# An attention block with two score pipelines: other queues and order for the first stacks, a doubled scratch, and products of ones

### What does this kernel compute?

```python
mod = (_silu(c) @ wmod).reshape(8, 6, 1, -1)
sa, ca, ga, sb, cb, gb = (mod[:, i] for i in range(6))     # ga, gb: sign kept, size at least 0.25
h = _layernorm(x) * (1 + ca) + sa
x = x + ga * attn(h, Wq, Wk, Wv, Wo)       # 16 heads of 16 dims, causal softmax, scale 1/sqrt(8)
h = _layernorm(x) * (1 + cb) + sb
xr, xk = (mu * h + (1 - mu) * h_prev for mu in (mu_r, mu_k))    # h_prev: the token before
x = x + gb * sigmoid(xr @ W_r.T) * (relu(xk @ W_k.T) ** 2 @ W_v.T)
```

### What does the change do?

Six things change. The slots of K0 and Q1 are exchanged (K0 now second, Q1 third), with the saves and the first load of each batch moved to fit. The scratch has two halves, used by even and odd batches, so a save waits for loads of two batches before. The first stacks' 24 DMAs are shared otherwise: SP now issues the queries' and some of the keys' (17), ScalarE the other seven, and ScalarE's middle part of Q1 stands ahead of its high part of K1. On VectorE the SiLU goes ahead of the first statistics, and the second batch's statistics ahead of K1's remainder. On GpSimd the memset of `v_ones` goes ahead of the low parts and the second `inverse_std` between the low parts of Q1 and K1. And a new function `keep_busy` issues products of a row of ones with itself, whose results nobody reads: eight before the condition products, six after them, twelve after the last piece of the last output projection.

```diff
@@ -39,26 +39,26 @@
 OT_AT = 47
 
 PE_AT = {
-    "HT": (-45,), "Q0": (-41, -39), "Q1": (-31, -29), "K0": (-23, -22), "K1": (-10, -9),
+    "HT": (-45,), "Q0": (-41, -39), "K0": (-31, -29), "Q1": (-23, -22), "K1": (-10, -9),
     "V0": (10, 13), "V1": (34, 37), "OB0": (63,), "OB1": (89,), "WO": (93, 94, 97, 98),
     "H2T": (110,), "KT": (117, 118), "R": (123, 125), "KV": (127, 129),
 }
 ACT_AT = {
-    "HT": -44, "Q0": -38, "Q0_mid": -36, "Q1": -28, "Q1_mid": -26, "K0": -21, "K0_mid": -19,
+    "HT": -44, "Q0": -38, "Q0_mid": -36, "K0": -28, "K0_mid": -26, "Q1": -21, "Q1_mid": -19,
     "K1": -8, "K1_mid": -6, "V0": 14, "V1": 38, "OB0": 64, "OB1": 90, "H2T": 111,
     "half_k": 112, "half_r": 114, "KT": 119, "R": 126,
 }
 DVE_AT = {
     "stats_a": -56, "stats_b": -55, "aggr": -54, "norm_a": -50, "norm_b": -49,
-    "Q0": -37, "Q1": -27, "K0": -20, "K1": -7, "x1": 99, "stats1_a": 100, "stats1_b": 101,
+    "Q0": -37, "K0": -27, "Q1": -20, "K1": -7, "x1": 99, "stats1_a": 100, "stats1_b": 101,
     "aggr1": 102, "norm1_a": 105, "norm1_b": 106, "mix_k": 114, "mix_r": 116, "KV": 130,
 }
 POOL_AT = {
-    "std": -53, "Q0": -35, "Q1": -25, "K0": -18, "K1": -5, "wo": 58, "wv": 84, "std1": 103,
-    "square": 120, "y": 131,
+    "std": -53, "std1": 103,
+    "Q0": -35, "K0": -25, "Q1": -18, "K1": -5, "wo": 58, "wv": 84, "square": 120, "y": 131,
 }
 SP_AT = {
-    "x": -92, "save_Q0": -28, "save_Q1": -16, "save_K0": -16, "stack_0": -11, "save_K1": -4, "stack_1": 0,
+    "x": -92, "save_Q0": -29, "save_K0": -22, "save_Q1": -16, "stack_0": -12, "save_K1": -4, "stack_1": 0,
     "stack_2": 12, "stack_3": 24, "x_res": 56, "store": 134,
 }
 
@@ -193,7 +193,7 @@
         po_bank = ctx.enter_context(nc.psum_tensor("po", [P, N], F32))
         spare = [ctx.enter_context(nc.psum_tensor(f"spare{i}", [P, N], F32)) for i in range(2)]
 
-        scratch = nc.dram_tensor("stacks_dram", [2, 2, len(Q_PARTS), 2, HD, GH, N], BF16).ap()
+        scratch = nc.dram_tensor("stacks_dram", [2, 2, 2, len(Q_PARTS), 2, HD, GH, N], BF16).ap()
 
         st_ready = sem("st_ready")
         st_read = sem("st_read")
@@ -259,15 +259,16 @@
         def bank_of(u, b):
             return START_BANK[u] if at_start(u, b) else spare[spare_no[u, b] % 2]
 
-        def first_stack(eng, g, i, seen):
+        def first_stack(eng, g, i, which_parts):
 
             u, stack, which = (("Q0", q_stack, Q_PARTS), ("K0", k_stack, K_PARTS))[i]
-            for part, done in enumerate((hi_done[u], mid_done[u], lo_done[u])):
-                eng.wait_ge(done, 1)
+            seen = (s_first_q, s_first_k)[i][g]
+            for part in which_parts:
+                eng.wait_ge((hi_done[u], mid_done[u], lo_done[u])[part], 1)
                 for s in range(len(which)):
                     if which[s] == part:
                         eng.dma_start(stack[s * HD:(s + 1) * HD, g, :, :],
-                                      parts[g * HD * GH:(g + 1) * HD * GH, i, 0, part, :]).then_inc(seen[g], 16)
+                                      parts[g * HD * GH:(g + 1) * HD * GH, i, 0, part, :]).then_inc(seen, 16)
 
         block = ctx.enter_context(nc.Block())
 
@@ -280,11 +281,10 @@
 
             def save(u, b):
                 i, half = (0 if u[0] == "Q" else 1), int(u[1])
-                if b > 0:
-                    for g in (2 * half, 2 * half + 1):
-                        n = b - 1 if half == 0 else b
-                        if n:
-                            sp.wait_ge(stacked[g], 16 * 2 * n)
+                for g in (2 * half, 2 * half + 1):
+                    n = b - 2 if half == 0 else b - 1
+                    if n > 0:
+                        sp.wait_ge(stacked[g], 16 * 2 * n)
                 sp.wait_ge(lo_done[u], b + 1)
                 for lo, hi in BLOCK_RUNS:
                     if i == 0:
@@ -292,7 +292,7 @@
                     else:
                         part = K_PARTS[lo]
                         src = parts[:, i, half, part:part + 1, :].to_broadcast([P, hi - lo, N])
-                    sp.dma_start(scratch[i, half, lo:hi].rearrange("s g d h n -> (g d h) s n"), src
+                    sp.dma_start(scratch[b % 2, i, half, lo:hi].rearrange("s g d h n -> (g d h) s n"), src
                                  ).then_inc(saved[u], 16)
 
             def stack_group(b, g):
@@ -305,7 +305,7 @@
                     sp.wait_ge(st_ready, st_seq["p2", UNITS * (b - 1) + SLOTS * (g + 1) - 1] + 1)
                 for i, stack in enumerate((q_stack, k_stack)):
                     sp.dma_start(stack[0:STACK, g, :, :].rearrange("p h n -> p (h n)"),
-                                 scratch[i, half, :, g % 2].rearrange("s d h n -> s d (h n)")
+                                 scratch[b % 2, i, half, :, g % 2].rearrange("s d h n -> s d (h n)")
                                  ).then_inc(stacked[g], 16)
 
             def load_shifts(gg):
@@ -331,8 +331,10 @@
                          ones_row[0:PARTS, :].unsqueeze(1).to_broadcast([PARTS, STEPS * GH, N])
                          ).then_inc(s_ones_stack, 16)
             load_x(1)
-            first_stack(sp, 0, 0, s_first_q)
-            first_stack(sp, 1, 0, s_first_q)
+            first_stack(sp, 0, 0, (0, 1, 2))
+            first_stack(sp, 0, 1, (1,))
+            first_stack(sp, 1, 0, (0, 1, 2))
+            first_stack(sp, 1, 1, (1, 2))
             save("Q1", 0)
             save("K1", 0)
             for S in range(END + 1):
@@ -507,11 +509,19 @@
                                             rhs=ident_f[:, :], start=True, stop=True)
                 last.then_inc(s_gate_units, 1)
 
+            def keep_busy(bank, n):
+
+                for _ in range(n):
+                    nc.tensor.matmul(bank[:, :], lhsT=ones_row[:, 0:P], rhs=ones_row[:, :], start=True, stop=True)
+
+            pe.wait_ge(s_ones_row, 1)
+            keep_busy(sq_bank[2], 8)
             pe.wait_ge(s_silu, 1)
             for i, j in enumerate((0, 1, 3, 4, 2, 5)):
                 last = nc.tensor.matmul(cond_bank[:, i * B:(i + 1) * B], lhsT=wm[:, j * C:(j + 1) * C],
                                         rhs=silu_c[:, :], start=True, stop=True)
             last.then_inc(s_setup_pe, 1)
+            keep_busy(sq_bank[2], 6)
             pe.wait_ge(s_const, 1)
             spare_unit("HT", 0, 0)
             for u in QK:
@@ -531,6 +541,8 @@
                         pv_blocks(group_due(off, S), kbs)
                 for u, b, piece in due(PE_AT, S):
                     spare_unit(u, b, piece)
+                    if (u, b, piece) == ("WO", B - 1, len(PE_AT["WO"]) - 1):
+                        keep_busy(sq_bank[(sq_seq["OT", GROUPS - 1] + 1) % SQ], 12)
                 if 0 <= S - GATE_AT < GATES:
                     gate_unit(S - GATE_AT)
 
@@ -639,11 +651,11 @@
             mid_part("Q0", 0)
             mid_part("K0", 0)
             hi_part("Q1", 0)
-            first_stack(act, 0, 1, s_first_k)
+            first_stack(act, 0, 1, (0, 2))
+            mid_part("Q1", 0)
             hi_part("K1", 0)
-            first_stack(act, 1, 1, s_first_k)
-            mid_part("Q1", 0)
             mid_part("K1", 0)
+            first_stack(act, 1, 1, (0,))
             for S in range(END + 1):
                 if 0 <= S - LAG < UNITS * B:
                     exp_tile(S - LAG)
@@ -795,14 +807,14 @@
                                         ).then_inc(s_zero, 1)
 
             nc.vector.memset(h2T[:, 0:1], 0.0).then_inc(s_zero, 1)
+            dve.wait_ge(s_tanh, 1)
+            own(nc.vector.scalar_tensor_tensor(out=tanh_c[:, :], in0=tanh_c[:, :], scalar=1.0,
+                                               in1=condT[:, :], op0=ALU.add, op1=ALU.mult))
+            nc.vector.tensor_scalar(silu_c[:, :], tanh_c[:, :], 0.5, None, ALU.mult).then_inc(s_silu, 1)
             dve.wait_ge(x_loaded, 16)
             norm_stats(x_in, 0, 0)
             norm_stats(x_in, 0, 2)
             norm_aggr(0, 0)
-            dve.wait_ge(s_tanh, 1)
-            own(nc.vector.scalar_tensor_tensor(out=tanh_c[:, :], in0=tanh_c[:, :], scalar=1.0,
-                                               in1=condT[:, :], op0=ALU.add, op1=ALU.mult))
-            nc.vector.tensor_scalar(silu_c[:, :], tanh_c[:, :], 0.5, None, ALU.mult).then_inc(s_silu, 1)
             norm_apply(x_in, x_norm, 0, norm_done, 0, range(TT))
             dve.wait_ge(s_setup_pe, 1)
             for i in range(4):
@@ -814,11 +826,11 @@
             low_part("Q0")
             low_part("K0")
             rest_part("Q1", 0)
-            rest_part("K1", 0)
             dve.wait_ge(x_loaded, 32)
             norm_stats(x_in, 0, 0)
             norm_stats(x_in, 0, 2)
             norm_aggr(0, 1)
+            rest_part("K1", 0)
             norm_apply(x_in, x_norm, 0, norm_done, 1, range(TT))
             for S in range(END + 1):
                 if S < UNITS * B:
@@ -935,10 +947,10 @@
             nc.gpsimd.affine_select(out=ident_f[:, :], in_=ident_f[:, :], compare_op=ALU.not_equal, fill=1.0,
```

(4 more changed lines are left out.)

### What did one profiled run look like?

How to read it: one execution, slowest core, us unless ns; L and a number is a source line. 1 busy time by engine, 2 the same in 40 slices (tenths; PEclk the granted TensorE clock), 3 DMA queues, 4 the chain that set the end, 5 groups by cost and what they waited for, 6 DMA issues and landing times. The chain is left out here.

```text
span 451.9 us, 9274 instructions
## 1 busy us (share of the span) xinstructions
PE 385.2 (85%) x2924; PEld 226.9 (50%) x2924; DVE 350.0 (77%) x1362; ACT 287.8 (64%) x598; POOL 198.9 (44%) x393
## 2 busy tenths in 40 slices
PE   3528798889899979997999998999999889998934
PEld 2415544445555645564555554565556444653524
DVE  3449788788989889888789898989988798863233
ACT  1313675677677757866587776876787658677512
POOL 3032345443555544465345455555546533544220
PEclk9958999999999999999899999999999999999886
DMA  4493355435534463354432653355335521200000
GB/s 148 84 220 111 123 179 178 131 104 175 176 121 136 152 201 108 129 193 152 132 126 91 207 163 121 129 171 171 112 134 180 182 99 56 84 10 26 0 23 25
DMA packets 47355, 57.21 MB, mean 127 GB/s; under 512 B 4251, under 2 KB 41163, under 8 KB 47307
## 3 DMA queue, kind: packets, MB, share of 16 engines
q1 hardware_dynamic: 46203, 55.44, 37.7%
q10 hardware_dynamic: 1104, 1.18, 1.6%
HBM read 28.91 MB, written 25.69 MB: 121 GB/s over the span
## 5 line engine op out<-in xcount | busy, mean ns | idle before, releaser
L708 DVE CUSTOM_DVE_ANT_0 sq<-sq,causal 128x256 f32<-128x256 f32 (+3 forms) x512 | 242.8, 512 | 47.8 <-PE sq L399 38.0
L547 ACT ACTIVATE probs<-st 128x384 f32<-128x384 f32 (+1 forms) x384 | 197.3, 530 | 97.7 <-PE st L367 94.7
L399 PE MATMUL sq<-k_stack,q_stack 96*128 96x256 bf16 (+3 forms) x512 | 135.1, 307 | 28.7 <-DVE max_row L708 11.2
L367 PE MATMUL st<-q_stack,k_stack 99*128 99x128 bf16 (+3 forms) x512 | 133.3, 302 | 8.7 <-ACT probs L547 4.9
L883 POOL TENSOR_SCALAR_AFFINE_SELECT probs<-probs 128x512 f32<-128x512 f32 x128 | 80.2, 643 | 57.4 <-ACT probs L547 57.0
L399 PEld LDWEIGHTS sq<-k_stack,q_stack 96*128 96x128 bf16 x512 | 47.6, 99 | 98.7 <-DVE max_row L708 38.3
L423 PE MATMUL po<-probs,v_ones 128*32 128x512 f32 (+3 forms) x1024 | 89.5, 444 | 0.0
L708 DVE DVE_READ_ACCUMULATOR2_ANT max_row<- 128x1 f32 x512 | 72.4, 141 | 0.0
L367 PEld LDWEIGHTS st<-q_stack,k_stack 99*128 99x128 bf16 x512 | 47.7, 98 | 38.2 <-ACT probs L547 23.6
L895 POOL TENSOR_TENSOR parts<-rest,parts 128x512 bf16<-128x512 f32 x30 | 34.8, 1161 | 52.9 <-ACT parts L604 52.9
L457 PE MATMUL spare<-hT,w_qk 128*128 128x256 f32 x116 | 36.7, 400 | 1.0 <-ACT hT L576 1.0
(11 more groups left out here) (84 smaller groups left out, 420.3 us busy)
## 6 DMA issues: line engine op xcount, KB each, us to landing
stacks_dram<-parts SPq DMA_DIRECT2D x30, 384.0 KB, 2.8
q_stack<-stacks_dram SPq DMA_DIRECT2D x30, 384.0 KB
k_stack<-stacks_dram SPq DMA_DIRECT2D x30, 384.0 KB
stacks_dram<-parts SPq DMA_DIRECT2D x30, 256.0 KB, 3.1
stacks_dram<-parts SPq DMA_DIRECT2D x30, 128.0 KB, 2.8
x_in<-in_x_dram SPq DMA_DIRECT2D x8, 256.0 KB, 9.0
x_res<-in_x_dram SPq DMA_DIRECT2D x8, 256.0 KB, 4.6
out_dram<-y SPq DMA_DIRECT2D x8, 256.0 KB, 7.9
```

The costliest lines, as they stand in the source:

```text
L367: last = nc.tensor.matmul(st_bank[n % ST][:, at:at + N - kb * P], lhsT=k_stack[0:SHIFTED, pg, h, kb * P:(kb + 1) * P], rhs=q_stack[0:SHIFT ...
L399: last = nc.tensor.matmul(sq_bank[n % SQ][:, at:end], lhsT=q_stack[0:STACK, g, h, qb * P:(qb + 1) * P], rhs=k_stack[0:STACK, g, h, 0:(qb + ...
L547: nc.scalar.activation(probs[:, gg % 2, h, lo:hi], st_bank[n % ST][:, 0:hi - lo], ACT.Exp, scale=SCALE).then_inc(st_read, 1)
L708: last = nc.vector.tensor_tensor_reduce(out=row, in0=row, in1=causal[:, N - (qb + 1) * P:N], scale=1.0, scalar=LOWEST, op0=ALU.add, op1=AL ...
```

### How long did it take before?

| | |
|---|---|
| median of three timed runs | 456.08 us |
| the profiled execution | 453.6 us, span 451.9 us, mean granted clock 0.961 |
| TensorE, VectorE, ScalarE, GpSimd busy | 385.2, 350.0, 287.8, 198.9 us |
| line 708, maxima of scores | 512 pieces, 242.8 us |
| line 399 and line 367, score products | 135.1 and 133.3 us |
| stack loads | 30 of the queries and 30 of the keys, 384 KB each |

### Faster or slower?

The kernel now needs 4.0% less time.

The changed kernel takes 436.81 us (median of 4 runs, 435.1 to 439.91); the kernel before, run beside it, 455.62 (454.53 to 456.64). The ratio is 0.9595 (95% interval 0.9534 to 0.9657): 4.0% faster. The forecast was 443.0, with 436 to 451 as its range. The two profiled executions therefore differ by 13.7 us and the two medians by 18.8.

The account below looks back on a forecast made before the run. Bound by a chain of program orders at the start, stack waits in the middle and a serial end; 6.6 + 6.0 + 0.5 = 13.1 off 453.6 gives 440.5, plus 2.5 is 443.0, range 436 to 451.

Parts of the forecast that it names:

- Start: 6.6 forecast: Kernel start: new orders and shared first copies bring the first maximum 7.2 us earlier, less 0.6; bounds 5.2 and 8.8.
- the push-back: Start: SiLU ahead of the first norm (0.45), ones delaying transposes (1.6), against a possible clock gain (2.1); +0.6 taken.
- Middle: 6.0 forecast: Batches' stack loads: six first-group waits go (7.5 us), new second-group waits cost 1.5; bounds 2.2 and 9.9.
- The scratch at nothing: Middle: the scratch's second half by itself costs nothing, as the bytes are the same.
- End: 0.5 forecast: Kernel end: twelve products of ones fill idle time and shorten the last transposes; 0.5 us, bounds -0.9 and 2.7.
- I keep that: Whole kernel: the timed median stays 2.5 us above the profiled execution, taking 440.5 to 443.0.
- (b): Start and end: ones lift the clock before the projections and keep it at the end; 17.5 us, 438.6; chance 0.15.
- (a): Whole kernel: the forecast itself, 13.1 us gained, 443.0; chance 0.45.
- (c): Middle: group 1 replaces group 0 as the wait in five batches; middle 2.2, total 9.3, 446.8; chance 0.20.
- (d): Start and end: slow ones make transposes 1.6 late; start 5.2, end -0.9, total 10.3, 445.8; chance 0.13.
- (e): Start: early first maximum, but the third group's stack stops the pipeline until its old time; 6.5 remain, 449.6; chance 0.03.
- (f): Middle: SP holds at K0's save for its low part, delaying the next shift load; slower, 470 at 3.0; chance 0.04.

Follow-up runs that it names:

- start-only: Kernel before with only the new first copies and the new start orders of ScalarE, VectorE and GpSimd; median 453.67 us, ratio 0.9861.
- second-group kernel: Changed kernel with the load of each batch's second group issued ahead of K1's save; 432.66 us, ratio 0.9493 to the kernel before.
- kernel with the norms freed: Second-group kernel with the memset ahead of the first `rstd` and K1's low part held until the second norm is done; 431.92 us, ratio 0.9517.

### Why was the prediction right, and where it missed?

**What bounds it.** The chain of program orders at the start, and the stack waits of the middle, were the right two places: start-only moved the first maximum by 6.4 us, and the waits at first groups are gone in every kernel with the new tables. The time, 436.81, lies 0.8 above the lower end of the range and below the 440 to 446 of the likeliest case.

**Start: 6.6 forecast, 5.98 measured.** `rstd` was to be released at 22.9, and 0.6 later with the push-back, so 23.5; it was at 23.54. The products were to begin at 23.7 and 0.6; they began at 23.96. The term that failed is the norm at 1.12: 1.94 beside K1's low part, which the change put next to it, 0.82 too little and all of the 0.6 missed. The first norm likewise cost 0.41 more beside the memset. The push-backs came out otherwise than split: SiLU cost nothing instead of 0.45, by luck of this execution, as its input landed early enough for the statistics to begin at 5.14 (in the kernel without ones it landed 0.39 later, and they began at 5.54); the transposes began at 10.38, 0.96 later than before, some 0.7 of it the ones' (0.86 behind the norm's end, 0.15 in the kernel without ones). Together 0.96 against the 0.6 taken. The projections at 12.40 and 14.24 took 2.05 and 1.91 behind 6.3 us of ones in the changed kernel, and 1.10 and 1.03 in the second-group kernel. The rule of the Trainium skill (TensorE: Matmul & The Clock Gate, "What's actually happening") is that the array is throttled by default and activity lifts it. The second kernel agrees; in the first the clock rose too, but only behind those two projections (four products in 1.03 at 17.36). With the early rise the start gains 31.38 - 22.79 = 8.59, nearly the 8.8 that the forecast had as its bound.

**Middle: 6.0 forecast, 7.01 measured.** The six waits of 7.5 us went, as forecast. The waits that are left were to be 3.9 (9.9 - 7.5 + 1.5) and are 4.95. They stand where they were forecast, at five second groups: the two old ones, 0.91 and 1.54 before, are 1.45 and 1.09, and the three new ones 0.78, 0.67 and 0.96, 2.41 against the 1.5 taken. The longest, 1.45, is under the 1.5 named. So by waits alone the middle would have given 4.95, 1.05 less than forecast, and another 2.1 came that no term had: that 7.01 lies near 6.0 is luck.

Half of the 2.1 can be read at the end of the middle, where a stall costs more than its length. From the first maximum of batch five's third group to the last copy of `x_res` the kernel before took 144.95 us (288.83 to 433.78), the changed one 142.53 (278.26 to 420.79). That is 2.42 less, where only the kernel before had stack waits, 0.60 and 0.70. Another 0.41 there was its wait for a load of maxima, at 359.31, which the changed kernel does not have. The clock falls once, for 3.4 us, in both, and from the first maximum of the last batch's third group on, where it falls, both take 50.89. So 1.1 of the 2.1 is not the clock's. The other 0.9, before that, stays open. A drop of the clock behind a stall does not explain it either, as both kernels have one in batch four: the changed kernel behind the wait at 216.00, shown above, the kernel before behind its longest wait, the 2.0 of the earlier trace rows, which ended at 213.99; by stretches, kernel before:

```profile
215.40:218.90 3.50, 3.50 (x16) 1.48 (x9) 0.76 (x2) 1.06 (x2) 0.58 (x1) 0.52 0.57 170
```

The clock is 0.52, and the batch took 50.79 us from first reciprocal to first reciprocal where the others took 45.8 to 48.8; in the changed kernel it took 48.99. The load of group 0 was forecast 3 us earlier; in batch three it was issued 11.75 us ahead of the group's first product (145.49 to 157.24), before 7.2 ahead of where TensorE stood for it (155.95 to 163.16): 4.5 earlier.

**The scratch at nothing.** It costs nothing that shows, and beside the new slots it also brings nothing that shows.

**End: 0.5 forecast, 0.70 measured.** 0.45 of it is the transposes, 1.08 to 0.63. The clock fell again before the products behind them, as in the forecast.

**The sum and the offset.** 13.1 forecast, 13.7 measured between the profiled executions; the start came out 0.6 below its term, the middle 1.0 and the end 0.2 above theirs, so part of the agreement is that they offset one another. The forecast's time is 6.2 above the median all the same, and 5.6 of that is one term: "I keep that", the 2.5 by which the median of before lay above its profiled execution. After, the median lies 3.1 below its own. One execution was taken as if its distance from the median were a constant of the kernel. Executions of the changed kernel differ by 5 us (435.1 to 439.91). Whether clock drops behind stalls make this spread stays open: a timed run shows only its span and mean clock, and the kernels without any stack wait spread too, by 2.5 us (431.48 to 433.94) and 6.5 (429.37 to 435.87).

**The rivals.** (b), the clock holding throughout, did not occur in the profiled execution, though its time, 438.6, was nearest: by luck, as its 17.5 is further from 13.7 than the 13.1 of (a). (c) named the right successor, group 1, with the wrong size: 4.95 left instead of 7.7. (d) held in direction at the start, 0.96 of 1.6. (e) and (f) did not occur in the change; the giving back of the start, which (e) spoke of, is what the start-only kernel shows in its longest execution, though not at the third group's stack: 4.07 of 6.42 us were gone before its first wait for a stack from scratch.

### What carries over to other kernels?

Look for late work first in the order of programs that issue DMAs: twelve issues of about 0.68 us each stood ahead of a cast on the chain to the first maximum here, and a save put ahead of an independent load cost 1% of the kernel. Count a stall on an in-order TensorE at more than its length (2.42 us for 1.30 of stack waits at the end of the middle, at the same clock), and remove what is next late in the same change; half of such a pair may show little. Do not carry the distance between one profiled execution and the median over to another kernel.

### What did the runs show of the hardware?

- VectorE's norm (four 128x128 f32) takes 1.11 us by itself, 1.52 beside GpSimd's memset and 1.94 beside GpSimd's tensor-tensor, and is back at 1.11 with both moved away. It is four operations, and the first of them takes the loss. Beside the tensor-tensor (23.48 to 24.63) that one, alone, is this row, 0.35 in the kernel with the norms freed:

```profile
23.54 1.17 DVE L707 TENSOR_SCALAR x_norm<-x_in,mean_var,rstd 128x128 f32<-128x128 f32 x1 [1.49 <-POOL rstd L901]
```

  It ends 0.08 behind GpSimd's instruction; beside the memset (7.92 to 8.87) the first takes 0.95 and ends 0.08 behind it too. By the Trainium skill (SBUF — State Buffer, "SBUF: two separate sides") the port pair that the two engines share is an exclusive lock: whichever operation that uses it starts first has it for its whole instruction, and the other blocks. The rows agree. The loss, 0.82 and 0.41, is less than the 1.10 and 0.87 that remained of GpSimd's instructions.
- With ones first, the clock rose before the projections in some executions and not in others of nearly the same program. With eight ones of 3.6 us it rose at 4.5 to 6 us in three of the eight profiled executions and at about 17 in the other five, the changed kernel among them; with twelve at about 5 in both; in the four without ones at 15 to 17.
- The granted clock is printed as 1.00 at the start although products run at the lower level: four projections take 2.05 there and 1.03 later in the same stretch. Durations tell the level, the printed clock does not until it has first changed.
- A wait of 0.96 at 216.00 was followed by a clock drop in one execution, and one of 1.45 at 75.85 in the same execution was not; of the start-only kernel's, all four above 2 us were. Which stalls drop the clock these runs do not settle.
- What a drop costs can be read from the first maximum of the last batch's third group to the last copy of `x_res`, where the work is the same in all these kernels. Nine of the profiled executions, with one drop of 3.4 us there, took 50.87 to 50.90 us, and two without a drop (no ones, one scratch) 49.26: 1.6 us for the drop.
